# Node work between the edge loops of a four-layer graph network, as a pipeline over tiles

### Which function is being tuned?

```python
x = _layernorm(x + L0(x, edge_index, edge_attr_4, ...))       # tensor-product messages and update; L0 itself returns x + update
x = _layernorm(x + L1(x, node_vec1, src, dst, edge_attr_4, edge_attr_64, ...))
x = _layernorm(x + L2(x, node_vec1, edge_attr_16, edge_attr_4, src, dst, ...))
x = _layernorm(x + L3(x, edge_index, edge_attr_4, ...))       # as L0
...
# L1: h = the node's own features mapped and scaled by a = node_vec1, gathered by the edges' sources
sc_s = s @ sc_ws * a * _inv(S_IN)
h_s = s @ lin1_ws * a * _inv(S_IN)
h_v = jnp.einsum('nci,cd->ndi', v, lin1_wv) * a[:, :, None] * _inv(V_IN)
...
agg_s = jax.ops.segment_sum(mid_s, edge_dst, num_segments=n) * inv_nn
o_s = agg_s @ lin2_ws * a * _inv(S_MID)
pre_s = sc_s + o_s
scalars = jax.nn.silu(pre_s[:, :64])
gates = jax.nn.sigmoid(pre_s[:, 64:96])
gated = gates[:, :, None] * pre_v
...
# L2: mean over a node's edges (cnt at least 1), then
alpha = scal @ Wa * a * inv96
conv = jnp.concatenate([out_s, out_v.reshape(n, 3 * MUL1)], axis=1)
return sc + alpha * conv
```

### Which lines change?

Three functions replace the passes: `after_product` (layers 0 and 3), `between_filters` (from layer 1 to 2) and `after_filters` (layer 2). In each, every engine runs over the tiles with an offset: the sums of a tile are mapped or turned back and added, statistics are taken, the square roots come in six groups of tiles, and a tile is normalised, transposed (columns 0 to 95 and 64 to 159), mapped and stored while later tiles are still added up. GpSimd clears the tiles of one common `acc` as they are read; in `after_filters` and at the end of the program it also normalises. Weights of the next layers are loaded in an earlier stage. The layer-2 count of edges becomes one more column of the map. To make room, the wide scatter goes by 6 columns instead of 7, and the stores that clear the wide records take 4 instead of 5 (110 instead of 88). The removed passes are in the listing above; new code, cut:

```diff
-    COLS = 7
+    COLS = 6
...
+acc = sb(top, "acc", [P, 5, NT * P])
+ws1 = (sb(top, "ws1_s", [NS, NS + 96]), sb(top, "ws1_v", [96, 192]))
...
+GROUPS = ((0, 5), (5, 10), (10, 15), (15, 20), (20, 23), (23, NT))
...
+normed_in = [t_ + 5 if t_ < 20 else 24 if t_ < 23 else 25 for t_ in range(NT)]
...
+def due(s):
+    return [t_ for t_ in range(NT) if normed_in[t_] == s]
...
+    def measure(dve, t_):
+        dve.wait_ge(x_ready, t_ + 1)
+        nc.vector.bn_stats(stats[:, t_, :], x[:, t_, :]).then_inc(stats_ready, 1)
+    def combine(dve, t_):
+        dve.wait_ge(stats_ready, t_ + 1)
+        nc.vector.bn_aggr(mv[:, t_, :], stats[:, t_, :]).then_inc(mv_ready, 1)
+    def add_eps(dve, j):
+        a, z = GROUPS[j]
+        dve.wait_ge(mv_ready, z)
+        nc.vector.tensor_scalar(rstd[:, a:z].unsqueeze(2), mv[:, a:z, 1:2], 1e-5, None, ALU.add).then_inc(eps_added, 1)
+    def root(act, j):
+        a, z = GROUPS[j]
+        act.wait_ge(eps_added, j + 1)
+        nc.scalar.activation(rstd[:, a:z], rstd[:, a:z], ACT.Sqrt).then_inc(rooted, 1)
+    def invert(dve, j):
+        a, z = GROUPS[j]
+        dve.wait_ge(rooted, j + 1)
+        nc.vector.reciprocal(rstd[:, a:z], rstd[:, a:z]).then_inc(inverted, 1)
+    def normalise(dve, t_):
+        dve.wait_ge(inverted, group_of[t_] + 1)
+        nc.vector.tensor_scalar(x[:, t_, :], x[:, t_, :], mv[:, t_, 0:1], rstd[:, t_:t_ + 1], ALU.subtract, ALU.mult).then_inc(normed, 1)
+    def normalise_on_gpsimd(pool, t_):
+        pool.wait_ge(inverted, group_of[t_] + 1)
+        nc.gpsimd.tensor_scalar(x[:, t_, :], x[:, t_, :], mv[:, t_, 0:1], rstd[:, t_:t_ + 1], ALU.subtract, ALU.mult).then_inc(normed, 1)
+    return measure, combine, add_eps, root, invert, normalise, normalise_on_gpsimd, x_ready, normed
...
+    def turn(pe, t_):
+        pe.wait_ge(normed, t_ + 1)
+        wait(pe, turned_out, t_ - 1)
+        nc.tensor.transpose(pT[t_ % 2][0:96, 0:P], x[:, t_, 0:96], ident[:])
+        nc.tensor.transpose(pT[t_ % 2][0:96, P:2 * P], x[:, t_, NS:C], ident[:]).then_inc(turned, 1)
+    def map_(pe, t_):
+        pe.wait_ge(turned_out, t_ + 1)
+        wait(pe, h_ready, t_ - 1)
+        wait(pe, own_ready, t_ - 1)
+        p, xt = pP[t_ % 2], xT[t_ % 2]
+        both = p[:, 0:2 * (C + nsc)].rearrange("p (a c) -> p a c", a=2)[:, :, 0:96]
+        nc.tensor.matmul(p[:, 96:C + nsc], xt[0:NS, 0, :], w_s[:], start=True, stop=False, skip_group_check=True)
+        nc.tensor.matmul(both, xt[:, 1, :], w_v[:].rearrange("k (a c) -> k a c", a=2), start=False, stop=True, skip_group_check=True).then_inc(mapped, 1)
+    def copy_turned(act, t_):
+        act.wait_ge(turned, t_ + 1)
+        wait(act, mapped, t_ - 1)
+        nc.scalar.copy(xT[t_ % 2][:], pT[t_ % 2][0:96, 0:2 * P].rearrange("k (a p) -> k a p", a=2)).then_inc(turned_out, 1)
+    def rows(act, t_):
+        act.wait_ge(mapped, t_ + 1)
+        wait(act, h_sent[t_ % HS], 16 * (t_ // HS))
+        nc.scalar.activation(hst[t_ % HS][:], pP[t_ % 2][:, 0:C], ACT.Copy, scale=attr[:, t_:t_ + 1]).then_inc(h_ready, 1)
+    def own_on_scalar(act, t_):
+        nc.scalar.activation(sconn[:, t_, :], pP[t_ % 2][:, C:C + nsc + 96], ACT.Copy, scale=attr[:, t_:t_ + 1]).then_inc(own_ready, 1)
+    def own_on_vector(dve, t_):
+        dve.wait_ge(h_ready, t_ + 1)
+        nc.vector.scalar_tensor_tensor(x[:, t_, :], pP[t_ % 2][:, C:2 * C], attr[:, t_:t_ + 1], x[:, t_, :], ALU.mult, ALU.add).then_inc(own_ready, 1)
+    def on_sync(sp):
+        for t_ in range(NT):
+            sp.wait_ge(h_ready, t_ + 1)
+            sp.dma_start(h_dram[t_ * P:(t_ + 1) * P, :], hst[t_ % HS][:]).then_inc(h_sent[t_ % HS], 16)
+        for h in range(HS):
+            sp.wait_ge(h_sent[h], 16 * len(range(h, NT, HS)))
+    return turn, map_, copy_turned, rows, own_on_scalar, own_on_vector, on_sync
...
+    def clear_on_vector(dve):
+        for a, pieces in loads:
+            nc.vector.memset(a[:], 0.0).then_inc(w_zero, 1)
+    def on_sync(sp):
+        sp.wait_ge(w_zero, len(loads))
+        for a, pieces in loads:
+            for dst, src in pieces:
+                sp.dma_start(dst, src).then_inc(w_in, 16)
+    def scale_on_vector(dve):
+        dve.wait_ge(w_in, 16 * count)
+        for ap, c in scaled:
+            nc.vector.tensor_scalar(ap, ap, c, None, ALU.mult).then_inc(w_ready, 1)
+        for ap in ones:
+            nc.vector.memset(ap, 1.0).then_inc(w_ready, 1)
+        dve.wait_ge(w_ready, len(scaled) + len(ones))
...
         with nc.Block() as block:
+            @block.tensor
+            def _(pe):
+                for s in range(NT + 3):
+                    for t_ in tiles(s):
+                        wait(pe, x_ready, t_ - 3)
+                        at = slice(t_ * P, (t_ + 1) * P)
+                        nc.tensor.matmul(back[t_ % 4][:, 0:NS], acc[:, 0, at], eye2[:], start=True, stop=False, skip_group_check=True)
+                        nc.tensor.matmul(back[t_ % 4][:, NS:C], acc[0:3 * NV, 1, at], ident[0:96, 0:96], start=False, stop=True, skip_group_check=True).then_inc(turned_back, 1)
+                    if not to_output:
+                        for t_ in due(s - 1):
+                            turn(pe, t_)
+                            if t_ > 0:
+                                map_(pe, t_ - 1)
+                if not to_output:
+                    map_(pe, NT - 1)
             @block.vector
             def _(dve):
+                if not to_output:
+                    clear_dve(dve)
+                for s in range(NT + 1):
+                    for t_ in tiles(s):
+                        dve.wait_ge(turned_back, t_ + 1)
+                        nc.vector.scalar_tensor_tensor(x[:, t_, :], x[:, t_, :], 2.0, back[t_ % 4][:, 0:C], ALU.mult, ALU.add).then_inc(x_ready, 1)
+                    if s - 1 in ends_at:
+                        invert(dve, ends_at[s - 1])
+                    for t_ in tiles(s):
+                        measure(dve, t_)
+                    if not to_output:
+                        for t_ in due(s):
+                            normalise(dve, t_)
+                    for t_ in tiles(s):
+                        combine(dve, t_)
+                    if s in ends_at:
+                        add_eps(dve, ends_at[s])
+                if not to_output:
+                    scale_dve(dve)
+            @block.sync
+            def _(sp):
+                if to_output:
+                    out_sp(sp)
+                else:
+                    weights_sp(sp)
+                    map_sp(sp)
+            @block.gpsimd
+            def _(pool):
+                for t_ in range(NT):
+                    if to_output:
+                        normalise_on_gpsimd(pool, t_)
+                    else:
+                        pool.wait_ge(turned_back, t_ + 1)
+                        nc.gpsimd.memset(acc[:, :, t_ * P:(t_ + 1) * P], 0.0).then_inc(cleared, 1)
+                if not to_output:
+                    pool.wait_ge(cleared, NT)
             @block.scalar
             def _(act):
+                for s in range(NT + 3):
+                    if s - 1 in ends_at:
+                        root(act, ends_at[s - 1])
+                    if not to_output:
+                        for t_ in due(s - 1):
+                            copy_turned(act, t_)
+                            if t_ > 0:
+                                rows(act, t_ - 1)
+                                own_on_scalar(act, t_ - 1)
+                if not to_output:
+                    rows(act, NT - 1)
+                    own_on_scalar(act, NT - 1)
...
-                EMPTY = 5
+                EMPTY = 4
...
+                    for ap, c in next_scales:
+                        nc.scalar.mul(ap, ap, c)
...
+            @block.tensor
+            def _(pe):
+                for s in range(NT + 3):
+                    for t_ in tiles(s):
+                        wait(pe, y_ready, t_ - 3)
+                        for q in range(5):
+                            last = nc.tensor.matmul(pO[t_ % 4][:, 0:192], acc[:, q, t_ * P:(t_ + 1) * P], wp[:, q, :], start=(q == 0), stop=(q == 4))
+                        last.then_inc(post, 1)
+                    for t_ in due(s - 1):
+                        turn(pe, t_)
+                        if t_ > 0:
+                            map_(pe, t_ - 1)
+                map_(pe, NT - 1)
+            @block.scalar
+            def _(act):
+                for s in range(NT + 3):
+                    for t_ in tiles(s):
+                        act.wait_ge(y_ready, t_ + 1)
+                        wait(act, z_ready, 2 * (t_ - 3))
+                        nc.scalar.activation(gates[t_ % 4][:], sconn[:, t_, 0:96], ACT.Sigmoid).then_inc(gated, 1)
+                    if s - 1 in ends_at:
+                        root(act, ends_at[s - 1])
+                    for t_ in due(s - 1):
+                        copy_turned(act, t_)
+                        if t_ > 0:
+                            rows(act, t_ - 1)
+                rows(act, NT - 1)
```

(221 more changed lines are left out.)

267 lines of the change are left out of this document (28 added, 239 removed).

### What does the profiler show before the change?

How to read it: one execution, slowest core, us unless ns; L and a number is a source line. 1 busy time by engine, 2 the same in 40 slices (tenths; PEclk the granted TensorE clock), 3 DMA queues, 4 the chain that set the end, 5 groups by cost and what they waited for, 6 DMA issues and landing times. The chain is left out here.

```text
span 4357.7 us, 86922 instructions
## 1 busy us (share of the span) xinstructions
PE 3626.4 (83%) x25332; PEld 2670.9 (61%) x25332; DVE 3087.4 (71%) x7137; ACT 1918.0 (44%) x6943; POOL 2580.7 (59%) x2563
## 2 busy tenths in 40 slices
PE   0699049899799997898888589999986999978886
PEld 0366048899622223688888558888876989942222
DVE  9533157787577776698888558888866777758887
ACT  0477036666500000577676246666634666630000
POOL 5777777777577774477777136666636777720000
PEclk9999579999999997799999869999988999999998
DMA  2477046664477763355555223333334222279997
GB/s 60 144 265 259 17 143 215 202 216 161 78 241 234 234 232 106 105 151 143 136 143 130 20 59 83 82 82 82 82 29 105 69 68 69 69 125 212 217 222 154
DMA packets 378155, 593.02 MB, mean 136 GB/s; under 512 B 142600, under 2 KB 308162, under 8 KB 365586
## 3 DMA queue, kind: packets, MB, share of 16 engines
q1 hardware_dynamic: 259746, 386.41, 31.8%
q0 software_dynamic: 115760, 204.34, 18.8%
q10 hardware_dynamic: 2496, 0.39, 0.1%
HBM read 394.31 MB, written 196.58 MB: 136 GB/s over the span
## 5 line engine op out<-in xcount | busy, mean ns | idle before, releaser
L938 PE MATMUL psa<-oh,msg 128*128 128x128 f32 x8800 | 1047.6, 278 | 295.1 <-ACT msg L845 245.3
L938 PEld LDWEIGHTS psa<-oh,msg 128*128 128x128 f32 x8800 | 1009.3, 193 | 328.9 <-issue 256.8
L1358 POOL DMA_INDIRECT rowb<-h_rows,recb x880 | 899.4, 1022 | 467.7 <-issue 215.5
L1488 PE MATMUL psa<-oh,cm 128*128 128x128 f32 x7920 | 994.6, 282 | 100.8 <-ACT cm L1387 71.8
L1488 PEld LDWEIGHTS psa<-oh,cm 128*128 128x128 f32 x7920 | 928.1, 194 | 175.0 <-issue 151.7
L1387 ACT ACTIVATE cm<-cm,recb 128x160 f32<-128x160 f32 (+1 forms) x2640 | 819.3, 390 | 200.4 <-DVE cm L1426 188.9
L800 POOL DMA_INDIRECT rowb<-in_x,recs x440 | 445.0, 1011 | 146.4 <-issue 121.2
L800 POOL DMA_INDIRECT rowb<-h_rows,recs x440 | 422.0, 959 | 155.5 <-issue 132.9
L281 POOL DMA_INDIRECT rec_s<-small_rec_s,pos_s x391 | 391.3, 1001 | 128.7 <-issue 128.7
L452 POOL DMA_INDIRECT rec_d<-stage,pos_d x391 | 375.3, 960 | 154.3 <-issue 124.3
L883 DVE TENSOR_TENSOR msg<-rowb,recs 128x384 f32<-128x384 f32 x440 | 245.2, 557 | 256.9 <-DMA rowb<-h_rows,recs 145.7
(11 more groups left out here) (272 smaller groups left out, 4619.2 us busy)
## 6 DMA issues: line engine op xcount, KB each, us to landing
rec_d<-empty_d SPq DMA_DIRECT2D x88, 735.0 KB
rec_lin<-rowsb SPq DMA_DIRECT2D x39, 1470.0 KB
stage<-rec_lin SPq DMA_DIRECT2D x55, 1029.0 KB
recb<-rec_d SPq DMA_DIRECT2D x220, 230.0 KB
xsb<-x_turned SPq DMA_DIRECT2D x140, 336.0 KB, 12.8
xsb<-x_turned SPq DMA_DIRECT2D x224, 168.0 KB, 12.1
recb<-rec_d SPq DMA_DIRECT2D x220, 70.0 KB
rowb<-h_rows,recb POOLq DMA_INDIRECT x880
```

Of the source, the lines that this page charges most:

```text
L938: last = nc.tensor.matmul(b[:, q * P:(q + 1) * P], m[:, k, q * P:(q + 1) * P], o[:, k, :], start=(k == 0), stop=(k == TPG - 1), skip_group ...
L1358: pool.indirect_dma_start(rowb[slot][:, k, :], None, h_dram, bass.IndirectOffsetOnAxis(recb[slot][:, k, IDX:IDX + 1].bitcast(U32), 0)).the ...
L1488: last = nc.tensor.matmul(b[:, q * P:(q + 1) * P], m[:, k, MB + q * P:MB + (q + 1) * P], o[:, k, :], start=(k == 0), stop=(k == TPG - 1), ...
```

### How fast was the old version?

| what | value |
|---|---|
| time, median of 3 runs | 4358.47 us (4349.08 to 4362.06) |
| profiled execution: its time, its span | 4359.52 us, 4357.7 us |
| busy share of the span: PE, PEld, DVE, ACT, POOL | 83%, 61%, 71%, 44%, 59% |
| mean granted TensorE clock | 0.939 of full speed |

### What did the forecast say?

Four node stretches, 357.7 us together, run one engine at a time with no edge work overlapping, so the span loses what they lose. Pipelining saves 26 + 45 + 20 + 6 - 4 = 93 us: 4265 us, range 4220 to 4310.

### Did it help?

About level: a run takes 0.36% less time than it did.

The changed kernel takes 4335.82 us (median of 14 runs, 4324.62 to 4357.65) against 4352.42 us before (median of 14, 4344.97 to 4366.39): a ratio of 0.9964, 95% interval 0.9952 to 0.9977. That is 16.6 us, where 93 were forecast. In `between_filters` the changed kernel leaves out the layer's own connection for the last two of the 25 tiles: VectorE's loop ends before their step, so line 754 runs 23 times.

The account below looks back on a forecast made before the run.

Parts of the forecast that it names:

- In one pipeline VectorE needs about 2.4 us a tile: Second node stretch: some eight VectorE operations at 0.3 to 0.4 us a tile, 66 us with 28 steps; 45 us saved.
- 68 to 95 us, by the clock granted: Second node stretch: TensorE's time in one pipeline, within a stretch estimated at 84 to 111 us, likeliest 97.
- waits between engines that eat the overlap: Every pipeline: with TensorE at half clock and the scatter outlasting the dense stage, near 4385 us; slower given 0.03.
- the map of the sums at its full-clock 41 us: Second node stretch: 41 us of TensorE work for the sums' map remains, beside 54 us for turning and mapping.
- I charge 4 us: Cost set against the savings: scatter gaps growing by perhaps 5 us, clearing stores lasting to the first edge loop's end.
- outlasts the dense stage of layer 0: Part of the strongest way to slower: scatter ends tens of microseconds after the dense stage, near 4385 us; slower given 0.03.
- 26 saved: First node stretch: turning back, turning and mapping remain, 1.9 to 2.9 us a tile, about 78 of 104 us.
- 20 saved: Third node stretch: counting joins the map, clearing and normalising go beside it; VectorE's chain some 43 us, 54 of 74.
- 6 saved: Last node stretch, 37.7 us before: GpSimd's normalising of 25 tiles and the final store still follow; 6 us saved.

### Why was the prediction wrong?

The main cause of the small gain is the order of work in the node stretch between layer 1's and layer 2's edge loops. It was forecast to fall from 142 to 97 us and fell by about 1 us, to 140.1. With nothing changed but that turning (a tile's two transposes) and mapping come one step later on TensorE and ScalarE, it took 85.3 us and the program 4284.27 us, a ratio of 0.9836 to the kernel before instead of 0.9964. The two profiled executions differ by 33 us where 93 were forecast. Of the 60 missing, 44 lie in this stretch and 24 in the first edge loop and the dense stage behind it (28 longer, 4 were charged). Another 10 lie in layer 3's edge loop and dense stage. The edge loop of layer 1, which was to stay as it was, came out 15 us shorter and hides as much.

- "In one pipeline VectorE needs about 2.4 us a tile", 66 us in all, and TensorE "68 to 95 us, by the clock granted", so with 16 us for both ends a stretch of 84 to 111 us: this is the step that failed. It let the two engines overlap fully. In the code as changed they do not: TensorE's next instruction after the map of one tile is a transpose that waits for VectorE to read that very map and then normalise an older tile. A step was 4.36 us at full clock, in which TensorE stood still for 1.37 us; one step later in order it was 2.78 us. The code showed this beforehand: on VectorE the tile that is due is normalised behind an operation that waits for the newest map. The forecast did name waits between engines that eat the overlap, but only as a way to a slower kernel, at 3%; they came in one stretch of four and took nearly its whole gain.
- The clock's part was seen as a range, not as a consequence, and the range held the map of the sums at its full-clock 41 us. The clock fell from 1.00 to 0.50 about 30 us into the stretch and came back only for short times. At half clock a step took 6.9 us; the map took 61.9 us over the stretch, and TensorE was busy for 107 us, above the forecast's 95. With 150 matmuls whose result nobody reads put into the gaps the clock stayed at 1.00 until the sums had run out, and the stretch took 119.7 us, of which these matmuls themselves cost about 8 at its start. So about 28 of the lost 55 us are the clock's and about 26 the order's. That activity of TensorE releases its throttle is also what the Trainium skill says, on the page "TensorE: Matmul & The Clock Gate", in the section "What's actually happening"; the filled run agrees, 1.00 against 0.50. The node stretch between layers 0 and 1 doesn't show it: there TensorE was busy without a gap in the records from 1730 to 1790 us and stayed at 0.50, and why is open.
- "I charge 4 us" for smaller parts in the scatter and smaller clearing stores: the size was wrong. The 110 clearing stores, still paced at one in two groups, ran to the end of the first edge loop, which became 22 us longer (600.9 against 578.9). With nothing changed but that the stores are spread to end at group 175 of 220, as before, the loop took 584.1 us and the program 4324.77 us; so 17 of the 22 us are theirs, and 5 stay open. The Trainium skill, "DMA: Bandwidth & Descriptors", section "Queues, rings and completion order", has each DMA engine serve its queues in turn, packet by packet. A DMA share of 1.02 in the 30 us where the gathers came late, against 0.85 without the stores, fits such sharing; the order of the packets was not looked at.
- The forecast feared that the scatter, with parts of 6 instead of 7 columns, outlasts the dense stage of layer 0. It does, by little: its gaps grew by 16 us (154.3 to 170.7), not by 5. In the changed kernel the dense stage's last copy ended at 1712.2 us, half a microsecond after the last issue of the scatter, and the next stage began at 1719.2; before, 1691.0 and 1691.8. That smaller parts are the cause was not tried.
- "26 saved" in the first stretch (behind layer 0) was 20, and it ran at clock 0.50 throughout; "20 saved" in the third (behind layer 2) was 29 (79.7 to 51.0 us up to the first gather, where the forecast counted 74 up to an earlier point); "6 saved" in the last (behind layer 3) was 6. In sum these terms held (55 against 52). In the third stretch the change also moves the count of edges into the map and clearing and normalising to GpSimd; how much of the 29 us is the pipeline's was not tried.
- With both edits, turning one step later and the stores spread, the program took 4268.77 us, 4 us from the forecast. This is partly by luck: the second stretch then gave 56 us instead of 45, and the loops and dense stages of layers 0 and 3 took about 22 us more than before the change, where 4 were charged.

Open: why the edge loop and the dense stage of layer 3 were 4 to 5 and 1 to 7 us longer in all traces of the change, and what makes the edge loop of layer 1 wander (621 to 634 us with the change, 635.6 before).

### What carries over to other kernels?

When passes become a pipeline, write down for each engine what its next instruction waits for, within the same step: here a result that went out to another engine and came back within the step cost the whole way, and one further step of offset took that away. Test the offset first, it is a change of one number; here it made the stretch 55 us shorter and the program of 4336 us about 1.3% faster. When a buffer is cut, look at every count that paces its transfers; here bulk stores that ran beside the last gathers of a loop cost 17 us.

### What was not expected of the hardware?

- More matrix work made a stage faster: 150 added matmuls took a stretch from 140.1 to 119.7 us, because the granted clock stayed at 1.00 instead of falling to 0.50 in the midst of the stretch.
- TensorE can be busy nearly all the time in the records and still run at half clock: 75.72 of 84.50 us in the first node stretch, granted 0.50. These busy times are themselves those of half clock.
- GpSimd normalises a tile of 128 by 160 in 0.892 us where VectorE takes 0.348 us, and this is not hidden. In the third stretch GpSimd's last normalising ended 7.7 us after VectorE's last operation, and in the last stretch it is the chain that ends the program (22.08 of 31.9 us busy).
